# The state update of a linear-attention kernel: each head's 128 key features as one whole stationary in place of two halves of 64 columns

## The diff under test

Each update of a head's main features is one matmul with all 128 feature columns as the stationary and all 128 output partitions, in place of two matmuls with 64 columns each that write partitions 0 to 63 and 64 to 127. The rest features (line 436) and the products with the state on lines 394 and 397 stay as they are.

```diff
@@ grow_state
                     for h in (HPB * b + i for i in heads):
                         c = (h - HPB * b) * DE
-                        for half in HALVES:
-                            mm = nc.tensor.matmul(s01[half, b, c:c + VW], kf[:, h, half], v1[:, h, :],
-                                                  start=(k == 0 and h == HPB * b), stop=True, skip_group_check=True)
+                        mm = nc.tensor.matmul(s01[:, b, c:c + VW], kf[:, h, 0:P], v1[:, h, :],
+                                              start=(k == 0 and h == HPB * b), stop=True, skip_group_check=True)
@@ grow_delta
                     for h in (14, 15):
-                        for half in HALVES:
-                            nc.tensor.matmul(B[half, (h - 14) * DE:(h - 14) * DE + VW], kf[:, h, half], v1[:, h, :],
-                                             start=(h == 14), stop=True, skip_group_check=True)
+                        nc.tensor.matmul(B[:, (h - 14) * DE:(h - 14) * DE + VW], kf[:, h, 0:P], v1[:, h, :],
+                                         start=(h == 14), stop=True, skip_group_check=True)
```

## The computation

```python
def taylor_exp(x):                      # x: (b, h, l, 16)
    x2 = (x[..., :, None] * x[..., None, :]).reshape(*x.shape[:-1], d * d) / r2
    return jnp.concatenate([ones, x / rrd, x2 / rd], axis=-1)
...
qf, kf = taylor_exp(q), taylor_exp(k)
A = jnp.tril(jnp.einsum('bhnf,bhmf->bhnm', qf, kf))
y = jnp.einsum('bhnm,bhme->bhne', A, v)
z = 1.0 / (jnp.einsum('bhlf,bhlf->bhl', qf, jnp.cumsum(kf, axis=2)) + EPS)
out = (y * z[..., None]).transpose(0, 2, 1, 3).reshape(b, l, 16 * 64) @ Wo
x = layernorm(x + out)
...                                     # then x = layernorm(x + ffn(x))
```

## Where the time went without the edit

| | before |
|---|---|
| time, median of 3 runs | 368.48 us (368.35 to 369.24) |
| the profiled execution | 369.39 us, its span 367.6 us |
| granted TensorE clock, mean | 0.992 |
| PE (matmul) busy | 350.3 us, 95% |
| PEld (weight load) busy | 279.2 us, 76% |
| DVE / ACT / POOL busy | 261.6 / 254.8 / 187.2 us |
| chain that ended last | PE 84%, DVE 9%, issue 2% |
| line 420 (`grow_state`), PE busy | 34.3 us in 840 records |
| line 431 (`grow_delta`, halves), PE busy | 6.8 us in 120 records |

### One profiled run, no edit

The page is one execution under the profiler, slowest core; times in us unless marked ns, Lnnn a source line. Parts: engine busy times, 40 slices in busy tenths (PEclk is TensorE's granted clock), DMA queues, the critical chain, the costliest instruction groups (busy, mean ns, idle before and its releaser), DMA issues.

```text
span 367.6 us, 13701 instructions
## 1 busy us (share of the span) xinstructions
PE 350.3 (95%) x5695; PEld 279.2 (76%) x5695; DVE 261.6 (71%) x680; ACT 254.8 (69%) x513; POOL 187.2 (51%) x284
## 2 busy tenths in 40 slices
PE   7888999999999999999999999999999999999892
PEld 5575878878887887888788788878778787878651
DVE  3634477767877776787777678777767868775885
ACT  3575658778786876878687687858758676876371
POOL 4797506872634647463464726346473634611133
PEclk9998999999999999999999999999999999999998
DMA  7910000000000000000000000000000000000000
GB/s 242 286 68 2 4 2 4 4 7 2 10 4 10 2 6 8 2 9 4 9 3 8 6 2 9 2 11 4 9 4 2 9 3 11 3 9 4 0 4 21
DMA packets 5534, 7.37 MB, mean 20 GB/s; under 512 B 673, under 2 KB 4321, under 8 KB 5473
## 3 DMA queue, kind: packets, MB, share of 16 engines
q1 hardware_dynamic: 5328, 6.41, 5.6%
q10 hardware_dynamic: 144, 0.09, 0.1%
HBM read 5.45 MB, written 1.05 MB: 18 GB/s over the span
## 4 chain that ended last, share of the span: by engine, by line
PE 84%; DVE 9%; issue 2%; POOL 1%; DMA 1%; ACT 1%; SPq 0%; POOLq 0%; DVEq 0%; ACTq 0%
PE ef L394 9%; PE ef L397 8%; PE abcd L348 8%; PE s L420 7%; PE abcd L350 7%; PE abcd L349 7%; PE ef L459 5%; PE ef L406 5%; DVE hsum L996 3%; PE ef L348 3%; DVE at L898 3%; PE abcd L436 2%; PE abcd L308 2%; PE abcd L339 2%; PE abcd L449 2%
## 5 line engine op out<-in xcount | busy, mean ns | idle before, releaser
L1227 POOL TENSOR_TENSOR kf<-k 128x1088 f32<-128x1088 f32 x30 | 66.6, 2247 | 19.0 <-PE abcd L436 16.7
L397 PE MATMUL ef<-v,at 128*64 128x66 f32 x1024 | 61.1, 224 | 0.0
L394 PE MATMUL ef<-st,qf 128*64 128x66 f32 x960 | 60.4, 227 | 0.0
L397 PEld LDWEIGHTS ef<-v,at 128*64 128x64 f32 x1024 | 51.4, 140 | 0.9 <-issue 0.8
L394 PEld LDWEIGHTS ef<-st,qf 128*64 128x64 f32 x960 | 49.5, 140 | 2.0 <-issue 0.2
L719 ACT ACT_TABLE_LOAD x32 | 41.1, 1283 | 1.7 <-PEq L1380 1.1
L898 DVE SCALAR_TENSOR_TENSOR at<-abcd,cst 128x1024 f32<-128x1024 f32 x32 | 37.6, 1216 | 4.9 <-ACT abcd L679 4.9
L679 ACT ACTIVATE abcd<-abcd,cst 128x1024 f32<-128x1024 f32 x32 | 33.5, 1085 | 10.7 <-PE abcd L339 8.4
L686 ACT ACTIVATE v<-abcd 128x512 f32<-128x512 f32 x30 | 17.8, 592 | 27.6 <-PE abcd L436 27.6
L420 PEld LDWEIGHTS s<-v,kf 128*64 128x64 f32 x840 | 28.1, 137 | 9.7 <-issue 7.8
L978 DVE TENSOR_TENSOR prod<-ef,mix_all 128x512 f32<-128x512 f32 x28 | 19.2, 687 | 21.1 <-PE ef L350 21.1
(11 more groups left out here) (214 smaller groups left out, 871.2 us busy)
## 6 DMA issues: line engine op xcount, KB each, us to landing
out<-x_all SPq DMA_DIRECT2D x16, 64.0 KB, 1.6
xT_all<-xT SPq DMA_DIRECT2D x1, 960.0 KB, 7.3
w_raw<-w1T SPq DMA_DIRECT2D x1, 768.0 KB, 4.3
w_raw<-w2T SPq DMA_DIRECT2D x1, 768.0 KB, 9.4
w_raw<-wkv SPq DMA_DIRECT2D x1, 640.0 KB, 5.1
wo_sb<-wo SPq DMA_DIRECT2D x1, 512.0 KB, 8.8
wqk_sb<-wqk SPq DMA_DIRECT2D x1, 256.0 KB, 2.9
cst<-consts SPq DMA_DIRECT2D x1, 128.0 KB, 4.0
```

Of the source, the lines that this page charges most:

```text
L394: nc.tensor.matmul(ef[half, p, c:c + VW], qf[k % 2][:, h, half], st[:, h, :], start=first, stop=False, skip_group_check=True)
L397: mm = nc.tensor.matmul(ef[half, p, c:c + VW], at[:, h, half], v1[:, h, :], start=first and not k, stop=True, skip_group_check=True)
L1227: nc.gpsimd.tensor_tensor(out4, here, ahead, ALU.mult).then_inc(kp_ready, 1)
```

## Timing with the edit

Slower: a run takes 4.1% more time than it did.

| | before | after |
|---|---|---|
| time, median (same chip, 4 runs each) | 368.79 us | 383.7 us |
| ratio | | 1.0408 (95% interval 1.0382 to 1.0434) |
| the profiled execution, its span | 369.39, 367.6 us | 382.73, 380.9 us |
| granted TensorE clock, mean | 0.992 | 0.991 |
| PE / PEld busy | 350.3 / 279.2 us | 365.0 / 302.2 us |

A forecast was written before the change was run, and what follows sets the result against it. TensorE was taken to bound the kernel: 32 records at 0.115 us plus some 0.1 us of entry, against 2.54 us, give +1.24 us per chunk, times 15 chunks +18.6 us. Predicted 387.5 us, range 379 to 396.

The forecast's parts named there:

- The updates lie on the path of TensorE, and what they lose is passed on almost whole: TensorE's chain: four state-update pieces per chunk, 2.54 us together; their loss or gain passes on almost whole, PE hardly waiting.
- The halves must overlap: State updates before the change: loads of the two halves overlap, as 29 ns per record is far less than 54.
- A whole load takes about 107 ns, is not hidden, and a record takes 115 ns: Changed updates: a 66-column pass is too short to hide a 128-column load; 107 to 124 ns per record, 115 likely.
- Some 0.1 us of entry per chunk: Entry into update pieces: about 0.15 us each before; most now follow a whole stationary and lose it, leaving some 0.1 us.
- The sum: Whole kernel: 3.68 us plus some 0.1 per chunk against 2.54, +1.24 us, times 15 chunks +18.6 us; 387.5 us predicted.
- The rival: State updates: whole loads hide, 58 ns per record, entries vanish, 1.87 us per chunk, near 359 us; chance of faster 0.14.

## Looking back

### Why the prediction was right, and which terms were off

The main cause of the slowdown from 368.79 to 383.7 us: a record with a whole fp32 stationary is paced by its weight load, 111 ns for 128 columns, so a head (two records) takes 222 ns, while the four records of its two halves had run side by side in 117. What shows it: with 96 columns in the stationary a record took 85 ns, with 64 it took 59, and with nearly half of the moving columns taken away it stayed at 112. And with the half-width records kept but ordered so that neighbours wrote the same half, a record went from 29 to 58 ns and the kernel took 380.7 us where the kernel before took 367.94. After the change the updates of a chunk stand in four pieces of 8, 6, 14 and 4 records.

- *The updates lie on the path of TensorE, and what they lose is passed on almost whole.* Right for ten of the fifteen chunks, which grew by 0.9 to 1.5 us each. Off for the last five, which grew by about 0.53: TensorE had waited there for VectorE's masked scores, 0.61 us from one matmul's start to the next, and needed 0.21 after. The forecast said that PE hardly waits; it is busy for 95% of the span, but 2.0 us of its waits lie in these five chunks.
- *The halves must overlap, because 29 ns per record is less than the 54 ns that 64 columns of load cost.* Right, and shown by the order in which neighbours wrote the same half (58 ns). Leaving the second half out altogether left the update of seven heads at 0.96 us against 0.97.
- *A whole load takes about 107 ns, is not hidden, and a record takes 115 ns.* Right in kind, 4 ns too high: 111. The Trainium skill, page "TensorE: Matmul & The Clock Gate", section "LDWEIGHTS (loading the stationary operand)", puts a load at the number of columns divided by 1.2 in nanoseconds; an estimate from this figure is 107 for 128 columns and 80 for 96. The trace agrees within 5 ns: 111 and 85 ns per record. The Trainium skill, page "TensorEngine Tiling (Array Packing)", section "Key Properties", says that different tiles of the array can load and multiply in parallel. The trace agrees: 29 ns per record where neighbours are in different halves, against 58 in the same half.
- *Some 0.1 us of entry per chunk, since most pieces follow a whole stationary.* Right for the pieces of 6 and 14 records, which take slightly less than 111 ns times their records. The piece of 8, behind matmuls with 32 rows, still paid about 0.15 us (1.04 - 8 x 0.111). The piece of 4 paid about 0.22 (0.66 - 4 x 0.111) in the four chunks in which its first load came late, behind a wait for ScalarE, and nothing in the other eleven (0.39 us). So the pieces grew by 1.29 us in these four chunks and in the first one, and by 1.09 in the other ten, not by 1.24. The chunk from which the forecast took its 2.54 us was one of the four; in the ten the pieces before took 2.47.
- *A gain that the forecast did not have:* the transpose behind the piece of 14 had paid 0.26 us after half-width records and took 0.12 after whole ones. That leaves about 1.15 or 0.95 us for a chunk without the wait for VectorE; 1.12 and 0.90 were measured.
- *The sum.* Forecast +18.6 us on 15 chunks, 387.5 us (368.48 and 18.6 are 387.1); measured +14.9, 383.7 us. In the profiled executions (+13.3 us), the first chunk gave 1.5 us, nine chunks 9.2, and the last five 2.6. Three things share the difference of 5.3 us, by an estimate from these figures: the waits of the last five chunks took up 2.0 us (5 x 0.4), the transposes gave back about 2.0 (14 x 0.14, as the first chunk has none), and the pieces themselves cost about 1.3 less (1.16 us on average, not 1.24).
- *The rival, that whole loads hide behind the passes and the kernel ends near 359 us,* would have needed 58 ns per record; 111 ns were measured.

### What to carry to other kernels

For fp32 matmuls with a short moving operand, compare the load of the stationary with the pass: where the load is longer (here 111 ns for 128 columns, against about 58 for a pass of 66), fewer and wider instructions can cost more than narrow ones that write different output partitions and stand next to each other in the queue. The order counts nearly as much as the width: the same half-width records cost twice as much (58 ns, not 29) where neighbours used the same half. When a cost is multiplied over the stages of a loop, look for the stages in which the engine waits: here 2.0 us of waits stood in five of fifteen chunks, behind an average of 95% busy.

### What the runs showed that was not expected

- Matmuls in different halves of the array started out of program order. With all first halves ahead of all second halves, a first-half record of the next line started at 175.75 us, ahead of second-half records of the line before at 175.81 and 175.87. The Trainium skill, page "TensorE: Matmul & The Clock Gate", section "The mechanism", has matmuls start and end in strict program order. This trace differs in the starts, and the measurement decides. The early starts also made the reordering cheaper than expected, 12.8 us in place of 26: 8 records in two runs of four still took 0.45 us.
- Passing between half-width and whole stationaries has a price of its own: the same transpose took 0.26 us behind half-width records, 0.12 behind whole ones and 0.11 behind stationaries of 96 columns.
